# Three of the thirty re-read halves of each middle image moved to per-patch gathers and scatters, and their copies put into the first image

## The diff under test

Halves 27, 28 and 29 (the second half of tile 13 and tile 14) of images 0, 1 and 2 are no longer loaded, applied and stored whole. Their input is copied to the output within DRAM in the first image; with the last image's ten tiles these are 29 copies of 2 MB, of which eight are issued at the first image's last tile, where one of 4 MB was issued before. In the next image GpSimd gathers the chosen ones of their 12 patch columns into `kept`, one or two at a time in tiles 2 to 11, ScalarE applies `coef` at the new step `p`, and GpSimd scatters them in the tile after. GpSimd's wait for the copies stands ahead of its first such scatter. Tiles 4, 7 and 10 finish one half in place of two. The loops over tiles of GpSimd, SyncE and ScalarE in these images are written out.

```diff
...
-HALVES = 2 * LAST
-PER_IMAGE = 2 * TILES
+HALVES = 27
+SPARSE_BETWEEN = [(h // 2, h % 2 * HALF_COLS + w) for h in range(HALVES, 2 * LAST) for w in range(HALF_COLS)]
+SPARSE_STEP, SPARSE_GROUPS = 2, (1, 1, 1, 1, 1, 1, 1, 1, 2, 2)
+assert sum(SPARSE_GROUPS) == len(SPARSE_BETWEEN) and sum(SPARSE_GROUPS[::2]) == sum(SPARSE_GROUPS[1::2])
+PER_IMAGE = HALVES + 2
+TURNS = HALVES // SLOTS
...
-OUT_FIRST, OUT_LOOPED, OUT_LAST, OUT_RANKING = (0, 2, 2), (2, 2, 2), (2, 2, 2, 0), 2
-assert sum(OUT_FIRST) + sum(OUT_LOOPED) * (LOOPED - 2) + sum(OUT_LAST) + OUT_RANKING == HALVES
+COPIED = [*(2 * TILES * (IMAGES - 1) + h for h in range(2 * SPARSE_FIRST, 2 * SPARSE_END)),
+          *(2 * TILES * image + h for image in range(IMAGES - 1) for h in range(HALVES, 2 * LAST))]
+COPIES = (0, 0, 1, 2, 2, 1, 2, 2, 1, 2, 2, 1, 1, 2, 2, 8)
+assert sum(COPIES) == len(COPIED)
+OUT, OUT_RANKING = (0, 2, 2, 2, 1, 2, 2, 1, 2, 2, 1, 2, 2, 2, 2, 0), 2
+assert sum(OUT) + OUT_RANKING == HALVES and HALVES % SLOTS == 0
...
-ORDER = "o v0 a0 a1 a2 a3 a4 v1 a5 v2 d o a6 a7 v3 v4".split()
+ORDER = "o v0 a0 a1 a2 a3 a4 v1 a5 v2 d o a6 a7 v3 p v4".split()
...
+def halves_of(step):
+    counts = (*OUT, OUT_RANKING)
+    return range(sum(counts[:step]), sum(counts[:step + 1]))
+def group_of(step):
+    n = step - SPARSE_STEP
+    return n if 0 <= n < len(SPARSE_GROUPS) else None
+def patches_of(n):
+    first = sum(SPARSE_GROUPS[:n])
+    return [(p, *SPARSE_BETWEEN[p], n % 2 * HALF_COLS + p - first)
+            for p in range(first, first + SPARSE_GROUPS[n])]
+def patches_until(n, every=1):
+    return sum(SPARSE_GROUPS[m] for m in range(n, -1, -every))
...
+            PER_TURN = sum(SPARSE_GROUPS) // 2
+            def wait_to_gather(image, n):
+                if n == 0:
+                    pool.wait_ge(between_rows_ready, image)
+                    pool.wait_ge(kept_stored, 32 * image + CREDIT_STORED)
+                elif n >= 2:
+                    pool.wait_ge(between_scattered[n % 2],
+                                 16 * PER_TURN * image + 16 * (patches_until(n - 2, 2) - PER_TURN))
+            def gather_group(n):
+                for p, _, _, place_of in patches_of(n):
+                    nc.gpsimd.indirect_dma_start(patch(kept, place_of), None, x_rows,
+                                                 bass.IndirectOffsetOnAxis(ap=between_rows[:, p:p + 1], axis=0),
+                                                 bounds_check=ROWS - 1, oob_is_err=False)\
+                        .then_inc(between_gathered[n % 2], 16)
+            def wait_to_scatter(image, n):
+                pool.wait_ge(between_finished, len(SPARSE_GROUPS) * image + (n + 1 - len(SPARSE_GROUPS)))
+            def scatter_group(n):
+                for p, _, _, place_of in patches_of(n):
+                    nc.gpsimd.indirect_dma_start(out_rows,
+                                                 bass.IndirectOffsetOnAxis(ap=between_rows[:, p:p + 1], axis=0),
+                                                 patch(kept, place_of), None, bounds_check=ROWS - 1, oob_is_err=False)\
+                        .then_inc(between_scattered[n % 2], 16)
+            def differences(tile, buffer, r, loaded, count, image=0, scattered=None, gathered=None):
                 pool.wait_ge(loaded, 16 * count)
                 fill(tile, buffer, PAIR_A, 0)
+                if scattered is not None:
+                    if scattered == 0:
+                        pool.wait_ge(copied, 16 * len(COPIED))
+                    wait_to_scatter(image, scattered)
                 fill(tile, buffer, SINGLE, 0)
+                if scattered is not None:
+                    scatter_group(scattered)
+                if gathered is not None:
+                    wait_to_gather(image, gathered)
                 columns_at_edge(tile, buffer, r)
+                if gathered is not None:
+                    gather_group(gathered)
                 fill(tile, buffer, PAIR_B, 0)
...
-                for u in range(1, RING):
-                    differences(tile + u, ring[u], u, ring_loaded[u], loads[u] + 1)
-                with pool.Fori(1, LOOPED) as g:
-                    for u in range(RING):
-                        differences(tile + RING * g + u, ring[u], u, ring_loaded[u], loads[u] + g + 1)
+                    for t in range(1, LAST):
+                        u = t % RING
+                        differences(tile + t, ring[u], u, ring_loaded[u], loads[u] + (t // RING + 1), image,
+                                    group_of(t - 1), group_of(t))
...
             number_rows()
-            pool.wait_ge(copied, 16 * SPARSE)
             pool.wait_ge(rows_ready, 1)
...
-                    sp.wait_ge(kept_stored, 32 * image + CREDIT_STORED)
+                    if isinstance(image, int) and image == 0:
+                        sp.wait_ge(kept_stored, CREDIT_STORED)
+                    else:
+                        scattered = 16 * patches_until(len(SPARSE_GROUPS) - 1, 2) * image
+                        for b in range(2):
+                            sp.wait_ge(between_scattered[b], scattered)
                     load_tile(tile + 2, kept, kept_loaded)
...
+                for t in range(TILES):
+                    load_ahead(image, t // RING, t % RING, last)
+                    if t == 0:
+                        for h in range(2):
+                            sp.wait_ge(applied, PER_IMAGE * image - PER_IMAGE + h + 1)
+                            store_half(TILES * image - 1, h, kept[:, h * HALF:(h + 1) * HALF], kept_stored)
+                    finish_halves(image, halves_of(t))
+                finish_halves(image, halves_of(TILES))
                 load_first_again(image)
...
-            def copy_tile(tile):
-                sp.dma_start(out[bass.ds(tile, 1)].rearrange("a p f -> (a p) f"),
-                             x[bass.ds(tile, 1)].rearrange("a p f -> (a p) f")).then_inc(copied, 16)
+            def copy_half(half):
+                pixels = slice(half % 2 * HALF, (half % 2 + 1) * HALF)
+                sp.dma_start(out[half // 2, :, pixels], x[half // 2, :, pixels]).then_inc(copied, 16)
...
+            copies = list(COPIED)
+            for t in range(1, TILES):
+                load_ahead(0, t // RING, t % RING)
+                if t == 2:
+                    load_first_again(0)
+                for _ in range(COPIES[t]):
+                    copy_half(copies.pop(0))
...
+            def apply_group(image, n):
+                per_turn = sum(SPARSE_GROUPS) // 2
+                act.wait_ge(between_gathered[n % 2], 16 * per_turn * image + 16 * (patches_until(n, 2) - per_turn))
+                for _, t, w, place_of in patches_of(n):
+                    v = patch(kept, place_of)
+                    done = nc.scalar.activation(v, v, ACT.Identity, scale=coef[:, t, 0, w:w + 1],
+                                                bias=coef[:, t, 1, w:w + 1])
+                done.then_inc(between_finished, 1)
...
+                    elif kind == "p":
+                        if group is not None:
+                            apply_group(image, group)
...
+                    first = HALVES * HALF_COLS
+                    nc.vector.scalar_tensor_tensor(out=between_rows[:],
+                                                   in0=mask_bank[:, first:first + len(SPARSE_BETWEEN)],
+                                                   scalar=-float(NOT_A_ROW), in1=between_numbers[:],
+                                                   op0=ALU.mult, op1=ALU.add).then_inc(between_rows_ready, 1)
+                    settle()
+                    nc.vector.tensor_scalar(between_numbers[:], between_numbers[:], float(TILES * PARTS * COLS), None,
+                                            ALU.add)
...
```

More of the change, by code:

```diff
@@ L144, in groupnorm_patch_topk @@
         shift = sb("shift", [PARTS, TILES])
+        between_numbers = sb("between_numbers", [PARTS, len(SPARSE_BETWEEN)], INT32)
+        between_rows = sb("between_rows", [PARTS, len(SPARSE_BETWEEN)], UINT32)
         minus_half = sb("minus_half", [PARTS, TILES])
@@ L215, in groupnorm_patch_topk @@
         copied = sem("copied")
+        between_rows_ready = sem("between_rows_ready")
+        between_gathered = [sem(f"between_gathered{b}") for b in range(2)]
+        between_finished = sem("between_finished")
+        between_scattered = [sem(f"between_scattered{b}") for b in range(2)]
         numbers_ready = sem("numbers_ready")
@@ L223, in groupnorm_patch_topk @@
         block = ctx.enter_context(nc.Block())
-        CONSTANTS = 22
+        CONSTANTS = 24
         CREDIT_PLACE, CREDIT_VERTICAL, CREDIT_BORDER, CREDIT_EDGES, CREDIT_DOWN = 1, 3, 1, 1, 1
@@ L230, in groupnorm_patch_topk @@
         places = [*ring, kept]
-        plan = output_plan()
         dense_there = [ring[2][:, 0:HALF], ring[2][:, HALF:], kept[:, 0:HALF], kept[:, HALF:]]
@@ L311, in _ @@
                                          base=BANDS - 1, pattern=[[BANDS, TILE_CH]], channel_multiplier=-1))
```

(71 more changed lines are left out.)

## What the kernel has to compute

```python
xn = _gn(x)                                   # 32 groups, no affine
s = 0.5 * _grad_mag(xn) + 0.5 * jnp.abs(xn)   # |horizontal| + |vertical|
sp = s.reshape(n, C, 8, 32, 8, 32).mean(axis=(3, 5)).reshape(n, C, 64)
ranks = jnp.argsort(jnp.argsort(-sp, axis=1), axis=1)
mask = ranks < 128                            # by patch, over the channels
out = x + xn * mask                           # the mask spread over its patch
```

## Where the time went without the edit

| what | value |
|---|---|
| time, median of 3 runs (lowest to highest) | 2017.46 us (2015.81 to 2018.6) |
| the profiled execution: its own time, its span | 2015.38 us, 2013.7 us |
| PE busy | 1372.6 us, 68% of the span |
| VectorE (DVE) busy | 1512.2 us, 75% |
| ScalarE (ACT) busy | 1629.5 us, 81% |
| GpSimd (POOL) busy | 1466.4 us, 73% |
| moved by DMA | 780.85 MB, mean 388 GB/s |

### One profiled run, no edit

The page is one execution under the profiler, slowest core; times in us unless marked ns, Lnnn a source line. Parts: engine busy times, 40 slices in busy tenths (PEclk is TensorE's granted clock), DMA queues, the critical chain, the costliest instruction groups (busy, mean ns, idle before and its releaser), DMA issues. The chain is left out here.

```text
span 2013.7 us, 16417 instructions
## 1 busy us (share of the span) xinstructions
PE 1372.6 (68%) x3528; PEld 673.0 (33%) x3528; DVE 1512.2 (75%) x2081; ACT 1629.5 (81%) x2437; POOL 1466.4 (73%) x1039
## 2 busy tenths in 40 slices
PE   5999989877777876867687677768767776820000
PEld 2444444433333333433343333333333333410000
DVE  7988898788787787879878777888878787782110
ACT  4999999897888988999788888899878988951643
POOL 7999899767766766757776667759766766746776
PEclk8999999888788888978888898889889888865555
DMA  5798789679999999999999999999999999969996
GB/s 250 330 379 329 275 334 382 265 312 418 430 433 429 432 431 432 404 406 398 426 430 431 435 428 432 433 382 389 429 434 429 431 433 432 376 279 395 398 365 257
DMA packets 60906, 780.85 MB, mean 388 GB/s; under 512 B 16035, under 2 KB 16035, under 8 KB 25264
## 3 DMA queue, kind: packets, MB, share of 16 engines
q1 hardware_dynamic: 40112, 742.41, 88.3%
q0 software_dynamic: 20736, 37.85, 5.1%
HBM read 549.45 MB, written 310.38 MB: 427 GB/s over the span
## 5 line engine op out<-in xcount | busy, mean ns | idle before, releaser
L643 PE MATMUL vertical<-ring,plus 128*128 128x512 f32 (+1 forms) x1200 | 666.8, 640 | 303.4 <-ACT vertical L794 303.1
L317 POOL TENSOR_TENSOR pair<-ring 128x960 f32<-128x960 f32 x360 | 637.9, 1792 | 30.5 <-DVE scratch L1011 21.9
L645 PE MATMUL vertical<-ring,minus 128*128 128x512 f32 (+1 forms) x1200 | 632.7, 611 | 0.0
L840 DVE BATCH_NORM_STATS2 stats<-ring 128x6 f32<-128x512 f32 x960 | 582.3, 678 | 25.4 <-DMA ring<-in_x_dram 14.4
L800 ACT ACTIVATE thrown<-ring,record 128x1024 bf16<-128x1024 f32 x480 | 548.1, 1142 | 8.8
L739 ACT ACTIVATE again<-again,coef 128x1024 f32<-128x1024 f32 x360 | 416.1, 1227 | 165.8 <-DMA again<-in_x_dram 165.8
L867 DVE TENSOR_REDUCE sums<-pair 128x2 f32<-128x1920 f32 (+1 forms) x212 | 455.1, 2147 | 84.6 <-POOL pair L317 84.0
L323 POOL TENSOR_TENSOR pair<-ring 128x960 f32<-128x960 f32 x120 | 269.2, 2243 | 296.2 <-DVE sums L867 272.3
L643 PEld LDWEIGHTS vertical<-ring,plus 128*128 128x128 f32 x1200 | 240.3, 211 | 576.1 <-ACT vertical L794 362.5
L645 PEld LDWEIGHTS vertical<-ring,minus 128*128 128x128 f32 x1200 | 250.3, 209 | 296.7 <-issue 296.7
L794 ACT ACTIVATE vertical<-vertical 128x960 f32<-128x960 f32 x320 | 303.6, 949 | 24.9 <-PE vertical L645 24.9
(11 more groups left out here) (111 smaller groups left out, 1295.2 us busy)
## 6 DMA issues: line engine op xcount, KB each, us to landing
ring<-in_x_dram SPq DMA_DIRECT2D x59, 4096.0 KB, 23.4
again<-in_x_dram SPq DMA_DIRECT2D x98, 2048.0 KB, 14.9
out_dram<-again SPq DMA_DIRECT2D x98, 2048.0 KB, 14.0
kept<-in_x_dram SPq DMA_DIRECT2D x4, 4096.0 KB, 23.7
out_dram<-kept SPq DMA_DIRECT2D x8, 2048.0 KB, 10.8
ring<-in_x_dram SPq DMA_DIRECT2D x4, 1024.0 KB, 7.9
out_dram<-ring SPq DMA_DIRECT2D x2, 2048.0 KB, 9.6
out_dram<-ring,pair POOLq DMA_INDIRECT x64, 8.5
```

The source lines that it names most:

```text
L317: return nc.gpsimd.tensor_tensor(part.rearrange("p (r c) -> p r c", r=PATCH), xs[:, w, :, 2:], xs[:, w, :, 0:PATCH - 2], ALU.subtract)
L643: nc.tensor.matmul(v[:, first:end], plus[:], xs[:, first + 2 * PATCH:end + 2 * PATCH], start=True, stop=False)
L645: done = nc.tensor.matmul(v[:, first:end], minus[:], xs[:, first:end], start=False, stop=True)
L840: nc.vector.bn_stats(stats[:, k, :], buffer[:, k * BN:(k + 1) * BN])
```

## Expected

The prediction took DMA to bound the images that write output, and compute the first image. It summed 2017.5 - 24 (two thirds of 36 us net gain) + 6 (copies) to about 2000 us, range 1980 to 2026.

## Timing with the edit

The kernel needs nearly the same time, 0.42% less.

The changed kernel takes 2009.4 us (median of 7 runs, 2005.11 to 2012.48) against 2017.41 us before (7 runs). The ratio is 0.9958, 95% interval [0.9949, 0.9968]: 0.42% or about 8 us faster, where 17 us were forecast.

A forecast was written before the change was run, and what follows sets the result against it.

The forecast's parts named there:

- DMA sets the pace where output is written: In images writing output, DMA is busy 1.00 at 430 GB/s; removing 12.6 MB per middle image saves 29.3 us.
- The indirect transfers give 17.1 us an image back: In each middle image, 24 added indirect transfers at 0.71 us each cost 17.1 us, leaving a net gain of 12.2 us.
- Of the net 36 us a third is lost: Three tiles finishing one half need about 21 us of DMA, under VectorE's 23 us; two thirds, 24 us, were counted.
- The six further copies at the end of the first image cost 6 us: They need 29 us, mostly fit idle DMA around the first ranking; about 6 us are lost before image 1's first stores.
- GpSimd does its work in order and now stands waiting for ScalarE's step `p`: Strongest way to the slower side: GpSimd also waits for slots before its differences, losing 1 us a tile over 36 tiles.
- far case: GpSimd's waits lose 1 us a tile over 36 tiles, light tiles' gain gone too: near 2040 us; slower had chance 0.26.

## Review

### Why the prediction was right in direction and forecast twice the gain

The main cause of the small gain: of the 76 us that three halves less per middle image are worth, the gathers, scatters and steps that replace them take 52 us, and GpSimd's and ScalarE's new waits 15.5 us more. What is left is 8 us. The forecast gain of 17.5 us had terms of much the same size but for two: nothing for the waits, and 6 us for copies that cost nothing measurable in the changed kernel.

- **DMA sets the pace where output is written, and less traffic there makes it faster.** Right. With the gathers, steps and scatters left out the kernel took 1941.6 us, 75.8 us below the 2017 us before.
- **The indirect transfers give 17.1 us an image back, 51 us in all, by the 0.71 us that each took of all sixteen engines before.** Right in size: the kernel with them but with nobody waiting took 1993.5 us, 0.0257 of 2017 or 52 us above the one without. By the share of GpSimd's queue (7.5% of 2002.3 us, against 5.1% of 2013.7 us before) the added transfers took some 47 us of the sixteen engines (an estimate from these shares). With every row out of bounds the same issues and steps took 1957.2 us, so 36 of the 52 us are the data that is moved and 15.5 us are issues, skipped rows and ScalarE's steps, which the prediction did not count apart.
- **Of the net 36 us a third is lost, because the light tiles, with one half each, can't use what they free.** The size was near by luck, 76 us measured of 88 us of transfer; the reason isn't borne out. With the transfers left out DMA was busy for 0.97 or more of every stretch of 20 us away from the rankings, so the light tiles did use what they freed, and the third middle image, which has the same three light tiles, became 30.2 us shorter (464.8 to 434.6 us), all of its 29.3 us. The 12 us are missing in the first image, which ended 4 us later, and in middle images 1 and 2 (22.2 and 25.9 us gained). For image 1 spilled copies are a likely reason, as it still moved 186.8 MB, 5.5 MB less than before and not 12.6; that was not tried.
- **The six further copies at the end of the first image cost 6 us.** Wrong for the changed kernel: without the nine added copies it took 2010.1 us, as much as with them. DMA had been idle for 0.53 and 0.42 of the two stretches around the first ranking, and the copies filled them (0.99 and 1.00 after). Some 6.8 MB of them moved in image 1, which was 2.0 us longer with them in the profiled executions. Whether they would cost more once the waits are gone was not tried.
- **"GpSimd does its work in order and now stands waiting for ScalarE's step `p`."** This is the step that failed: the prediction named the wait, gave it the price of a far case (2040 us), and put nothing of it into the sum. It is no far case; it happened in each middle image. Taking GpSimd's wait for the steps away alone, with all transfers kept, gave 1996.3 us, 13 us below the changed kernel; taking ScalarE's wait for the gathers away as well gave 1993.5 us, 15.5 us below, and 24 us below the kernel before. The terms then add up: 75.8 - 52 - 15.5 = 8 us. The price of the far case does not come out of its own terms: 1 us lost in each of 36 tiles, on top of 2000 us, is 2036 us, and with the gain of 24 us gone too it is 2060 us.

What makes the wait cost time, when GpSimd idled over 100 us in each middle image before, is where it stands. From 910 to 1300 us GpSimd of the kernel before waited 88.0 us for VectorE, late in each tile, when it had done what others needed. In the changed kernel it waits 33.4 us for ScalarE early in the tile, ahead of the differences that VectorE needs, and VectorE's wait for GpSimd rises from 23.7 to 38.3 us.

Not every such wait cost DMA time. Of GpSimd's 22 waits in the three images, 16 took 1.5 to 4.4 us, behind a step `p` that stands late in ScalarE's tile and did not wait for its gather; DMA was busy for 0.97 or more of the stretches that hold them. The other six belong to the last two groups of each image, of two patch columns each, and there the wait feeds itself. In the first middle image GpSimd stood 6.8 us, so the next gather left later, ScalarE waited 9.7 us for it, and GpSimd then stood 11.4 us. Ring loads came 36.7 us apart instead of 29.3, and DMA fell from 0.98 to 0.89 of full in that stretch. In the stretches of 20 us around these groups DMA was busy for 0.94 and 0.89, 0.95 and 0.85, and 0.95 and 0.84 of the time in the three images, which is some 11.6 us of idle DMA (an estimate from these shares), near the 13 us that went with GpSimd's wait. With GpSimd not waiting DMA had 0.97 or more at these groups.

A gather takes GpSimd 1.04 us and lands 18.3 us after its issue in these images (medians of the trace; the slowest took 26.5 us). The Trainium skill states of GpSimd's DMAs, in "Perfetto Trace Analysis", section "DMA Instruction — SWDGE (GPSIMD)", that the profiler's end is when the last descriptor has been generated, not when the data has moved; this trace agrees, with 1.04 against 18.3 us. The Trainium skill's page "DMA: Bandwidth & Descriptors", section "Rules for kernel authors", advises to issue a DMA early and wait for its semaphore late. The changed kernel comes to a gather's result less than a tile (some 29 us) after its issue. For eight of the ten groups of an image that was late enough; for the last two ScalarE had to wait, 3.1 to 9.9 us each time.

### What to carry to other kernels

When work is moved onto an engine that has slack, price its waits and not only its busy time: an in-order engine that waits early in a step holds up everything behind it, even if it idles later in the same step. Look at where in the order of each engine the wait stands and at what is still on its way then: here the waits that cost DMA time were those behind two gathers at once. A whole step more between gather, use and scatter, or a wait at the point where the engine idles anyway, would follow from that, but neither was tried. Copies into a stretch that the trace shows idle for DMA can be free, but they have to be judged by the stretch and not by their size.

### What the runs showed of the hardware that was not expected

- An indirect transfer whose 128 rows are all out of bounds is not free: 72 of them with their 36 steps `p` took 15.5 us (1957.2 us, against 1941.6 us without them), and the packets are as many as with data (72,082 in the whole program in both cases).
- Gathers took 12.5 us from issue to landing at the end of the kernel before (median), and 18.3 us (14.3 to 26.5) in the middle images, where DMA is busy for 0.95 to 0.99 of the time. The data that they move is not what makes them slow there: with every row out of bounds and nobody waiting the gathers still took 17.0 us (11.5 to 24.9), against 17.8 us with data.
- The first image ended 1 to 6 us later in the profiled executions of all changed kernels than in that of before (401.0 us), even without the added copies (404.7 us). VectorE's three waits for ring loads between 105 and 160 us add up to 11 to 15 us in them, against 3.6 us before. All of them, the one without the added copies too, issue their first copy at 72 to 73 us, behind three loads of halves, and the kernel before issued its first at 92.7 us. That this copy is the reason was not tried.
